# Routed experts: the second matrix of an expert directly behind its own first matrix

**Profile.** How to read it: one execution, slowest core, us unless ns; L and a number is a source line. 1 busy time by engine, 2 the same in 40 slices (tenths; PEclk the granted TensorE clock), 3 DMA queues, 4 the chain that set the end, 5 groups by cost and what they waited for, 6 DMA issues and landing times.

```text
span 1876.9 us, 23713 instructions
## 1 busy us (share of the span) xinstructions
PE 1641.0 (87%) x7455; PEld 1206.5 (64%) x7455; DVE 1163.0 (62%) x2243; ACT 1011.5 (54%) x1942; POOL 985.0 (52%) x832
## 2 busy tenths in 40 slices
PE   4999984999955999899979999999999998599882
PEld 2677773888843667676646666666667666467561
DVE  5766664766657787879746665665666574632223
ACT  2254442565511777677775776676676675332222
POOL 3100002344342677777764775675685585178885
PEclk9999996999976999999989999999999999699996
DMA  6000004445335323232020111111121120268777
GB/s 224 1 12 18 17 23 147 120 123 138 76 99 146 81 45 102 46 102 57 12 104 18 44 32 30 38 54 28 35 62 27 27 58 27 73 146 193 184 176 177
DMA packets 98224, 146.40 MB, mean 78 GB/s; under 512 B 22871, under 2 KB 63516, under 8 KB 95270
## 3 DMA queue, kind: packets, MB, share of 16 engines
q1 hardware_dynamic: 69472, 106.75, 19.7%
q0 software_dynamic: 18432, 26.36, 7.8%
q10 hardware_dynamic: 10198, 11.80, 2.1%
HBM read 102.09 MB, written 36.41 MB: 74 GB/s over the span
## 4 chain that ended last, share of the span: by engine, by line
PE 36%; POOL 12%; issue 7%; DVE 7%; ACT 5%; DMA 4%; ACTq 0%; SPq 0%; DVEq 0%; POOLq 0%
PE bank L2165 7%; POOL acc_scratch L2984 5%; POOL STp_lo L1919 3%; PE bank L2220 3%; POOL rows L2968 3%; PE bank L2250 3%; PE bank L2264 2%; PE bank L2266 2%; PE bank L2251 2%; PE bank L2265 2%; PE bank L2238 2%; PE bank L1592 2%; ACT ST_use L2338 2%; PE bank L1603 2%; DVE nmax L1803 1%
## 5 line engine op out<-in xcount | busy, mean ns | idle before, releaser
L2525 POOL TENSOR_TENSOR STp_lo_use<-ST_use,STp_hi_use 128x512 fp32r<-128x512 f32 x256 | 337.9, 1330 | 186.2 <-ACT ST_use L2338 185.3
L1919 POOL TENSOR_TENSOR STp_lo<-ST,STp_hi 128x512 fp32r<-128x512 f32 x192 | 246.7, 1303 | 105.6 <-ACT ST L1677 104.8
L2416 DVE TENSOR_REDUCE nmax_use<-bank 128x1 f32<-128x512 f32 x256 | 173.1, 680 | 99.4 <-PE bank L2238 96.7
L2334 ACT ACTIVATE STp_hi_use<-bank 128x512 fp32r<-128x512 f32 x256 | 153.2, 599 | 148.8 <-PE bank L2266 147.0
L1803 DVE TENSOR_REDUCE nmax<-bank 128x1 f32<-128x512 f32 x256 | 171.7, 685 | 68.5 <-PE bank L1592 68.0
L1592 PE MATMUL bank<-rows_k,rows_q 65*128 65x512 f32 x256 | 130.2, 515 | 40.5 <-DVE nmax L1803 22.3
L1674 ACT ACTIVATE STp_hi<-bank 128x512 fp32r<-128x512 f32 x192 | 116.6, 607 | 73.3 <-PE bank L1603 72.9
L2338 ACT ACTIVATE ST_use<-bank 128x512 f32<-128x512 f32 x256 | 152.3, 595 | 2.3 <-POOL STp_lo_use L2525 2.3
L1677 ACT ACTIVATE ST<-bank 128x512 f32<-128x512 f32 x192 | 117.6, 613 | 0.0
L2984 POOL DMA_INDIRECT acc_scratch<-res,sidx_all x64 | 102.1, 1595 | 25.4 <-issue 18.9
L2250 PE MATMUL bank<-qs,ks 128*128 128x512 f32 x256 | 104.1, 407 | 10.1 <-ACT ST_use L2338 4.7
(11 more groups left out here) (463 smaller groups left out, 4633.2 us busy)
## 6 DMA issues: line engine op xcount, KB each, us to landing
stage<-in_W SPq DMA_DIRECT2D x16, 1024.0 KB, 4.9
Wgu<-in_Wgu SPq DMA_DIRECT2D x32, 384.0 KB, 3.4
rows_q<-hop_scratch SPq DMA_DIRECT2D x32, 256.0 KB, 4.2
ks<-ks SPq DMA_DIRECT2D x64, 128.0 KB, 2.2
rinv<-rinv_scratch SPq DMA_DIRECT2D x64, 128.0 KB, 2.9
rows_k<-hop_scratch SPq DMA_DIRECT2D x24, 256.0 KB, 5.6
hop_scratch<-qkp_hi SPq DMA_DIRECT2D x20, 256.0 KB
X<-acc_scratch SPq DMA_DIRECT2D x8, 512.0 KB, 5.6
```

The costliest lines, as they stand in the source:

```text
L1919: G.tensor_tensor(parts_of(u)[1], ST[u % TB], plain(parts_of(u)[0]), ALU.subtract).then_inc(low.sem, low.inc(u))
L2334: A.activation(STp[u % NHI][0], bk.ap, ACT.Exp)
L2416: V.tensor_reduce(nmax[:, (h % 2) * TB + j:(h % 2) * TB + j + 1], bk.ap, AX.X, ALU.max, negate=True).then_inc(bk.free, 1)
L2525: G.tensor_tensor(STp[u % NHI][1], ST[u % NFULL], plain(STp[u % NHI][0]), ALU.subtract).then_inc(low["pool"].sem, low["pool"].inc(u))
```

**Starting point.**

| what | value |
|---|---|
| median of 3 runs | 1887.33 us (1884.23 to 1887.83) |
| profiled execution, its time / its span | 1878.26 us / 1876.9 us |
| PE busy | 1641.0 us (87%) |
| DVE busy | 1163.0 us (62%) |
| ACT busy | 1011.5 us (54%) |
| POOL busy | 985.0 us (52%) |
| first gather to last issue of a store | 1635.39 to 1849.3 us |
| L2984, issue of the scatter-adds | 64, 102.1 us, mean 1595 ns |
| L2968, issue of the gathers | 64, 67.2 us, mean 1050 ns |
| L2956, result into `res` | 64, 28.0 us; idle before it 112.2 us, of it 101.5 us until a store landed |

**Reference program.**

```python
probs = softmax(x @ gate_weight.T); topw, topi = top_k(probs, 8); topw /= topw.sum(-1)
buf = zeros((32, 256, 256)).at[flat_e, pos].set(flat_x, mode='drop')   # up to 256 tokens an expert
gu = einsum('ech,efh->ecf', buf, gate_up_proj)                          # first matrix, 256 -> 2 x 192
gate, up = split(gu, 2, axis=-1)
h = silu(gate) * up
eo = einsum('ecf,ehf->ech', h, down_proj)                               # second matrix, 192 -> 256
out = (eo gathered back * flat_w).sum over a token's 8 experts
x = layernorm(x + out)
```

**Patch.** In one step TensorE now does the first matrix of expert e, the turn of the rows of e + 1, and the second matrix of e. VectorE does the product of e and the result of e in one step, ScalarE copies the rows of e + 1 after the silu of e. The loops have 32 steps, not 33. The number of instructions of each kind, the buffers and GpSimd's and the DMA queue's lists stay as they are. `places(2)` still stands ahead of the second matrix of expert 0; `high_table(3)` now stands behind the result of expert 0.

```diff
--- before.py
+++ after.py
@@ -2873,36 +2873,33 @@
                 m.then_inc(bank[y].full, 1)
 
             turn(0)
-            for e in range(E1 + 1):
+            for e in range(E1):
                 y, w = e % 2, e % WB
+                PE.wait_ge(w_in[w].sem, w_in[w][e, 2])
+                PE.wait_ge(bank[y].free, bank[y].free_at["rows1", e])
+                bk = bank[2 + y]
+                PE.wait_ge(bk.free, bk.use(("hidden a", e)))
+                for half in range(2):
+                    for c in range(DC):
+                        m = PE.matmul(bk.ap[:, half * CAP:(half + 1) * CAP], Wgu[w][:, c, half * P:(half + 1) * P], RT[y][:, c, :], start=c == 0, stop=c == DC - 1)
+                m.then_inc(bk.full, 1)
+                bk = bank[4 + y]
+                PE.wait_ge(bk.free, bk.use(("hidden b", e)))
+                for c in range(DC):
+                    m = PE.matmul(bk.ap[:, 0:CAP], Wgu[w][:, c, 2 * P:2 * F1], RT[y][:, c, :], start=c == 0, stop=c == DC - 1)
+                m.then_inc(bk.full, 1)
                 if e + 1 < E1:
                     turn(e + 1)
-                if e < E1:
-                    PE.wait_ge(w_in[w].sem, w_in[w][e, 2])
-                    PE.wait_ge(bank[y].free, bank[y].free_at["rows1", e])
-                    bk = bank[2 + y]
-                    PE.wait_ge(bk.free, bk.use(("hidden a", e)))
-                    for half in range(2):
-                        for c in range(DC):
-                            m = PE.matmul(bk.ap[:, half * CAP:(half + 1) * CAP], Wgu[w][:, c, half * P:(half + 1) * P], RT[y][:, c, :], start=c == 0, stop=c == DC - 1)
-                    m.then_inc(bk.full, 1)
-                    bk = bank[4 + y]
-                    PE.wait_ge(bk.free, bk.use(("hidden b", e)))
-                    for c in range(DC):
-                        m = PE.matmul(bk.ap[:, 0:CAP], Wgu[w][:, c, 2 * P:2 * F1], RT[y][:, c, :], start=c == 0, stop=c == DC - 1)
-                    m.then_inc(bk.full, 1)
                 if e == 0:
                     places(2)
-                if e:
-                    y, w = (e - 1) % 2, (e - 1) % WB
-                    bk = bank[6 + y]
-                    PE.wait_ge(bk.free, bk.use(("down1", e - 1)))
-                    for n, name in ((2, "hidden a"), (4, "hidden b")):
-                        PE.wait_ge(bank[n + y].free, bank[n + y].free_at[name, e - 1])
-                    for t in range(CT1):
-                        PE.matmul(bk.ap[:, t * D:(t + 1) * D], h_a[y][:, t * P:(t + 1) * P], Wda[w], start=True, stop=False)
-                        m = PE.matmul(bk.ap[:, t * D:(t + 1) * D], h_b[y][:, t * P:(t + 1) * P], Wdb[w], start=False, stop=True)
-                    m.then_inc(bk.full, 1)
+                bk = bank[6 + y]
+                PE.wait_ge(bk.free, bk.use(("down1", e)))
+                for n, name in ((2, "hidden a"), (4, "hidden b")):
+                    PE.wait_ge(bank[n + y].free, bank[n + y].free_at[name, e])
+                for t in range(CT1):
+                    PE.matmul(bk.ap[:, t * D:(t + 1) * D], h_a[y][:, t * P:(t + 1) * P], Wda[w], start=True, stop=False)
+                    m = PE.matmul(bk.ap[:, t * D:(t + 1) * D], h_b[y][:, t * P:(t + 1) * P], Wdb[w], start=False, stop=True)
+                m.then_inc(bk.full, 1)
                 if e == 2:
                     places(3)
                 if e in TABLE_AT:
@@ -2919,8 +2916,6 @@
             take_rows(0)
             for e in range(E1):
                 y = e % 2
-                if e + 1 < E1:
-                    take_rows(e + 1)
                 A.wait_ge(bank[2 + y].full, bank[2 + y].full_at["hidden a", e])
                 if e > 1:
                     for n, name in ((2, "hidden a"), (4, "hidden b")):
@@ -2928,33 +2923,33 @@
                 A.activation(act_a[y], bank[2 + y].ap[:, 0:CAP], ACT.Silu).then_inc(silu.sem, silu.inc((e, "a")))
                 A.wait_ge(bank[4 + y].full, bank[4 + y].full_at["hidden b", e])
                 A.activation(act_b[y], bank[4 + y].ap[FB:P, 0:CAP], ACT.Silu).then_inc(silu.sem, silu.inc((e, "b")))
+                if e + 1 < E1:
+                    take_rows(e + 1)
                 if e == 0:
                     numbered(3)
 
         def e_dve():
-            for e in range(E1 + 1):
+            for e in range(E1):
                 y = e % 2
                 if e == 3:
                     agree(3)
-                if e < E1:
-                    V.wait_ge(silu.sem, silu[e, "a"])
-                    if e > 1:
-                        V.wait_ge(bank[6 + y].full, bank[6 + y].full_at["down1", e - 2])
-                    V.tensor_tensor(h_a[y], bank[2 + y].ap[:, CAP:2 * CAP], act_a[y], ALU.mult).then_inc(bank[2 + y].free, 1)
-                    V.wait_ge(silu.sem, silu[e, "b"])
-                    V.tensor_tensor(h_b[y], bank[4 + y].ap[0:FB, 0:CAP], act_b[y], ALU.mult).then_inc(bank[4 + y].free, 1)
+                V.wait_ge(silu.sem, silu[e, "a"])
+                if e > 1:
+                    V.wait_ge(bank[6 + y].full, bank[6 + y].full_at["down1", e - 2])
+                V.tensor_tensor(h_a[y], bank[2 + y].ap[:, CAP:2 * CAP], act_a[y], ALU.mult).then_inc(bank[2 + y].free, 1)
+                V.wait_ge(silu.sem, silu[e, "b"])
+                V.tensor_tensor(h_b[y], bank[4 + y].ap[0:FB, 0:CAP], act_b[y], ALU.mult).then_inc(bank[4 + y].free, 1)
                 if e == 0:
                     agree(2)
+                bk = bank[6 + y]
+                V.wait_ge(bk.full, bk.full_at["down1", e])
+                if e > 1:
+                    V.wait_ge(stored[y].sem, stored[y][e - 2, CT1 - 1])
+                for t in range(CT1):
+                    m = V.tensor_scalar(res[y][:, t, :], bk.ap[:, t * D:(t + 1) * D], rows[e % RB][:, t, D + e:D + e + 1], None, ALU.mult)
+                m.then_inc(bk.free, 1)
+                if e == 0:
                     high_table(3)
-                if e:
-                    y = (e - 1) % 2
-                    bk = bank[6 + y]
-                    V.wait_ge(bk.full, bk.full_at["down1", e - 1])
-                    if e > 2:
-                        V.wait_ge(stored[y].sem, stored[y][e - 3, CT1 - 1])
-                    for t in range(CT1):
-                        m = V.tensor_scalar(res[y][:, t, :], bk.ap[:, t * D:(t + 1) * D], rows[(e - 1) % RB][:, t, D + e - 1:D + e], None, ALU.mult)
-                    m.then_inc(bk.free, 1)
                 if e in TABLE_AT:
                     addresses(TABLE_AT[e])
```

**After the run.** Slower: a run takes 0.77% more time than it did.

The changed kernel takes 1897.26 us (median of 9 runs, 1891.36 to 1904.39) against 1885.57 us for the kernel before (9 runs, 1875.14 to 1887.83). The ratio is 1.0077, with a 95% interval of 1.0057 to 1.0097: slower, by 14.5 us at the ratio (the medians themselves are 11.7 us apart).

What follows compares the result with a forecast made beforehand. GpSimd was taken to bound the routed experts, with TensorE's new chain too slow for the tail: expert 31 at 1685 + 27 x 6.2 = 1852.4, 6.5 us behind 1845.90. So 1887.3 + 6.5 = 1893.8 us, range 1888 to 1901.

Steps and rivals of the forecast that it cites:

- GpSimd bounds the stage at 6.43 us an expert, and the last five are a burst at 3.7 us: Routed experts: GpSimd's gathers and scatter-adds set the end, 6.43 us an expert; without gathers, a store pair takes 3.7 us.
- The chain of first matrix, silu, product and second matrix costs 6.2 us an expert: TensorE, every expert: matrices 5.07 us plus silu, product, handovers make 6.2 us, under GpSimd's 6.43 but over the tail's 3.7.
- The hole between the matrices: TensorE, between an expert's two matrices: silu 0.38, product 0.41, three handovers and first weight load an estimated 0.3 us.
- The first store comes 3 us earlier and 1 us is left at expert 4: First experts: expert 0's store about 3 us earlier; after places and tables 1 us left, expert 4's store near 1685.
- Landing, sums and norm unchanged: After the last expert's store: final landing, sums and norm keep their time, adding nothing to the 6.5 us.
- The sum: Whole kernel: 1887.3 us plus 6.5 us for expert 31's later store gives 1893.8 us.
- The other side that the prediction named: TensorE's chain at 5.95 us, whole 3 us start kept, only last two experts delay GpSimd: 1886 us; no separate chance given.

**Why the direction was right and the size half of what was measured.**

**The main cause.** The kernel got slower by 14.5 us (ratio 1.0077, 1.0057 to 1.0097) because TensorE now does an expert's second matrix directly behind the first, so that silu and product stand inside its chain. An expert costs TensorE 6.35 us, of which it is idle 0.57 us waiting for the product. GpSimd's gathers and stores need 6.43 us an expert while there are gathers, but 3.7 us in the last five, where only stores are left. Before, TensorE was two experts ahead and fed that burst without a wait, 18.67 us from the first store of expert 26 to that of 31; now they take 30.33 us, with GpSimd idle about 2.9 us ahead of the last four. That is 11.7 of the 15.5 us which the expert stage loses in the profiled executions, from the first turn of rows to the first store of expert 31 (219.9 us against 204.4). When the second matrix was started on the first part of the product, with nothing else moved, an expert cost 5.65 us, the burst 22.2 us, and the kernel 1.0026 (1.0004 to 1.0048) of the time before; the stage was 12.9 us shorter, 8.1 of them in the burst, at full clock, and about 1.6 by a shorter fall of the clock in the first experts. With VectorE's order put back, and the small routing matmuls in banks that are free, the loss stayed: ratio 1.0044 and 212.8 us from first turn to last expert, against 212.0 us with free banks alone and 204.4 us before.

**The other part, which the prediction did not see.** Small routing matmuls inside the first six steps write to banks 7 and 6. In the new order the second matrix right ahead of them writes the same bank, so TensorE waits about 1.1 us, four times, until VectorE has read the result; at the second of these waits its clock fell from 2.4 GHz to nearly 1.2 GHz (a granted clock of 0.57 and 0.55), which cost 3.2 us more. With these matmuls in the other of the two banks the stage was 7.9 us shorter (212.0 against 219.9 us), the ratio 1.0043 and not 1.0077, and the granted clock stayed at 1.00. The Trainium skill, "TensorE: Matmul & The Clock Gate", section "A second HAM failure mode: psum-queue depth-cycling", tells of a bf16 kernel that cycles through PSUM banks and whose TensorE idles shortly between groups of matmuls, often enough that the clock goes down and up again. The trace agrees as far as one such fall goes: TensorE was busy 7.94 us of the 10.5 us ahead of it, with two bank waits in them.

**GpSimd bounds the stage at 6.43 us an expert, and the last five are a burst at 3.7 us: right.** The changed kernel is at 142.5 us for 22 experts in the middle, 6.48 us each, near GpSimd's pace, and loses in the burst.

**The chain of first matrix, silu, product and second matrix costs 6.2 us an expert: 0.15 us too low.** The hole between the matrices was put at 1.09 us and measured 1.01 us: silu 0.38 and product 0.42 as forecast, and 0.21 for the handovers, which were an estimate of 0.3. The matrices themselves were taken as one span of 5.07 us, but in that span the second matrix of another expert began 0.17 us before the end of the first. Apart, and starting behind each other, they take 2.86 + 2.56 us less 0.08 of overlap: 5.34 us. Over 27 experts, as the prediction added them up, that is 27 x 0.15 = 4.1 us.

**The first store comes 3 us earlier and 1 us is left at expert 4: the step that failed.** The first store came 18.5 - 12.9 = 5.6 us earlier, counted from the first turn of rows, and not 3. The reason given, that expert 0 no longer stands behind the turn and first matrix of expert 1, holds for the matrix alone: the second matrix of expert 0 still stands behind the turn. What the forecast left out is that TensorE was idle 3.24 us ahead of that turn, waiting for the rows of expert 1, with the first matrix of expert 0 behind it; now that matrix runs in this time. Before:

```profile
1645.84 1.12 PE L2872 MATMUL bank<-ident,rows 128*128 128x128 f32 x4 [3.24 <-DMA rows<-tokens_scratch,gidx_all]
```

Yet expert 4 was 2.7 us late and not 1 us early: the waits for the bank and the clock behind them. 3.7 us of the miss are here, and 1.1 us more at the last of these waits, behind expert 5. The prediction counted the routing work as work that stands inside the chain, and put nothing for the bank that it writes.

**Landing, sums and norm unchanged: right.** From the first store of expert 31 to the end of the span it is 31.4 us, and was 31.0 us.

**The sum.** Predicted were 1893.8 us, 6.5 us over the kernel before; measured are 1897.26 us, within the range of 1888 to 1901, but the ratio says 14.5 us. The stage lost 15.5 us, 9.0 more than forecast: 3.7 and 1.1 us by the bank waits and the clock, 4.1 us by the chain. That the time lies in the range is partly luck, as the range was set without the bank waits. The other side that the prediction named was a chain of 5.95 us, so short that the end costs what the start gives, at 1886 us. By its own way of adding up it would be less: expert 4 at 1685.8 - 3 = 1682.8, expert 31 at 1682.8 + 27 x 5.95 = 1843.5, 2.4 us ahead of before, so 1884.9 us. But a lead of TensorE does not add up over the middle, as GpSimd keeps its 6.43 us and a result stands behind a landed store. Free banks and the earlier start of the second matrix together gave ratio 1.001 (0.9992 to 1.0029): experts 4 and 26 were both 4.0 us early, VectorE waited 87.0 us in all for stores to land (101.5 us before), and the burst was still 3.5 us longer.

**What stays open.** With TensorE's order put back and VectorE's as changed the kernel still took 1.0059 (1.0036 to 1.0082) or 1.0051 (1.0036 to 1.0067) of the time before, in two placings of the tables. The traces put 5.0 and 6.3 us of that into the first six experts (waits for a bank or for weights, then the lower clock) and 3.5 and 1.8 us into the last two. A run of that order free of both was not made, so what VectorE's order costs by itself is not known, only that it is not needed for the loss with free banks. ScalarE's order was never put back alone; in the changed kernel's list of waits from 1664 to 1875 us TensorE never waits for ScalarE, which speaks against a cost of it but does not show that there is none. The step from the bank waits to the fall of the clock is shown by the free banks, but not how long the fall lasts: with the second matrix started early and the same four waits it cost about 1.6 us and not 3.2.

**What to carry to other kernels.**

A lag of one item between two matmuls of a pipeline is a store of work: on average it may seem to gain nothing, here with 6.35 against 6.43 us an expert, and it is paid for where the slower engine's work gets shorter, as at the end of a list; ask at every change of order how far ahead the feeder is when the last burst comes. When the order of matmuls changes, write down the bank of every small matmul between them: one that falls behind a big one in the same bank makes TensorE wait for the reader. Where a product is made in parts, let the second matmul start on the first part: one moved wait took 0.70 us off each expert.

**What the hardware showed beside this.**

The issue of an indirect DMA by GpSimd took longer where VectorE was already doing a tensor_tensor with both inputs in SBUF. `high_table(3)` stands right behind the result of expert 0 in the changed kernel, and so beside the first store. The timeline:

```profile
1664.33 2.28 DVE L2805 TENSOR_TENSOR A<-place_hi,ramp 128x2048 fp32r<-128x2048 int32 x1
...
1664.69 3.42 POOL L2979 DMA_INDIRECT acc_scratch<-res,sidx_all  x1 [1.37 <-DVE res L2949]
```

The issue took 3.42 us where the same one takes 1.62 us in the kernel before, and ended 1.5 us after VectorE's instruction. TensorE's chain did not wait for it. In five of the six experiments a store was issued beside this instruction too; it took 3.26 to 3.42 us, and each ended 1.5 us after it. The kernel before has a case the other way round, where the two started 0.04 us apart:

```profile
1638.53 2.37 DVE L2805 TENSOR_TENSOR A<-place_hi,ramp 128x2048 fp32r<-128x2048 int32 x1
1638.57 0.96 POOL L2968 DMA_INDIRECT rows<-tokens_scratch,gidx_all  x1 [0.30 <-issue]
```

There the gather took its usual 0.96 us and VectorE 2.37 us, not 2.28. In the changed kernel the same gather started 0.05 us behind the instruction and took 3.08 us, which is the 2 us by which the first turn of rows shifts against the first gather. The Trainium skill, "SBUF — State Buffer", section "Who interferes with whom", states that a VectorE instruction with two SBUF inputs contends with a GpSimd instruction that reads SBUF, and infers that a tensor_tensor does not hold up the writing of descriptors by GpSimd. An indirect DMA takes its row numbers from a tile in SBUF (`sidx_all`), so the first could be what is seen; no run here tells the two apart. What was measured is that the whole issue is longer.
